# Mixture of experts: three row blocks gathered together, the residual sum in the tile loop, results scattered straight to the output

## Chip, cores and metric

One core of one Trainium2 chip. The metric is device time in microseconds of one execution of the whole program, as a median of several runs.

## What is computed

Two transformer-like layers on a state x of 4 x 1024 tokens with 256 features, all in float32. The change touches only the last step of the second layer, a mixture of eight experts of which each token uses the best one:

```python
h = _layernorm(x) * (1 + cb) + sb            # per batch row: cb, sb, gb
x = x + gb * _L1_ffn_ref(h, ...)

# _L1_ffn_ref, with 4096 tokens n, 8 experts e
gates = softmax((x @ w_red) @ wg_n.T)
scores, idx = max(gates), argmax(gates)
h = gelu((x @ W1[idx]) + b1[idx])            # 256 -> 512
o = (h @ W2[idx]) + b2[idx]                  # 512 -> 256
return o * scores[:, None]
```

## The kernel before, in words

`c.X`, [128 x 32 x 256], holds the whole state in SBUF, 32 tiles of 128 tokens. `c.rows1[:, b, 5, :]` holds the gate vector gb of batch row b, repeated on all partitions; rows 3 and 4 hold sb and 1 + cb. `moe` has three blocks. A block ends in a barrier of all engines; each engine goes through a DRAIN before it.

**Routing block (L1786).** SyncE loads sixteen weight tiles, ScalarE the two biases. In eight groups q of four tiles, VectorE takes the statistics of the state (L1935, L1941), GpSimd the power for the reciprocal deviation (L1818, L1820), ScalarE normalizes (L1850), VectorE multiplies and adds (L1956, L1959) into `hrow`, TensorE transposes and forms the logits (L1892, L1900), and SyncE stores each group of `hrow` to `h_dram` (L1797). Then VectorE alone works through the assignment of tokens to experts: the score of each token (L2000, L2001), the counts, then each token's place. The tokens are sorted by expert into NT = 39 tiles of 128 places, of which 896 places are padding. The outcome is `token_in` (which row each place reads), `token_out` (which row it writes; padding writes to rows past the end of the 4096) and `expert` (one per tile). The last instruction is L2050.

**Tile loop (L2078).** GpSimd gathers a tile of rows from `h_dram` by `token_in` into one of three `hs` buffers (L2085), and scatters each finished `ys` tile to `y_dram` by `token_out` (L2095). Its order of work is: gathers 0 to 2, and then, for each n, gather n+3 and scatter n. Per tile n, TensorE transposes `a` (L2134), turns the `hs` of tile n+2 (L2116), multiplies tile n+1 with W1 (L2123, `go_up`), and multiplies tile n with W2 (L2142). VectorE adds b1 to tile n+1 (L2187, `add_b1`), then b2 to tile n (L2196) into `ys`; ScalarE copies the transposes out of PSUM (L2157, L2165) and does the GELU (L2161). SyncE counts landed scatters and so frees `ys` buffers (L2103).

**Last block (L2207).** SyncE loads y back in token order in four pieces (L2235). VectorE multiplies each tile by its score and by gb (L2226), GpSimd and VectorE in turn add the result to the state (L2213), and SyncE stores the eight groups to `out` (L2239).

Of the kernel before, what the change touches and what calls it, by code (L numbers as in the profile page):

```python
# [1702 lines left out]
def moe(c, out):  # L1703
# [3 lines left out]
    h_dram = nc.dram_tensor("h_dram", (TILES * P, DM), F32, kind="Internal").ap()  # L1707

    y_dram = nc.dram_tensor("y_dram", ((TILES + NT) * P, DM), F32, kind="Internal").ap()
    sem = lambda n: c.sem("moe_" + n)  # L1710
    with ExitStack() as own:
# [8 lines left out]
        score = sb("score", [P, TILES])  # L1720
# [3 lines left out]
        with ExitStack() as st:  # L1724
# [23 lines left out]
            tile_no = sb1("tile_no", [P, NT])  # L1748
            mx = sb1("mx", [P, TILES])
# [30 lines left out]
            inv_ready, invs_ready, tokens_ready = sem("inv"), sem("invs"), sem("tokens")  # L1780
            QS = 2 * B

# [3 lines left out]
            with nc.Block() as block:  # L1786

                @block.sync
                def _(sp):
# [5 lines left out]
                    for q in range(QS):  # L1795
                        sp.wait_ge(rows_ready, q + 1)
                        sp.dma_start(h_dram[q * TJ * P:(q + 1) * TJ * P, :].rearrange("(t p) n -> p t n", p=P),  # L1797
                                     rows_of(q)).then_inc(h_stored, 16)
                    sp.wait_ge(h_stored, 16 * QS)

                @block.gpsimd
                def _(pool):
# [27 lines left out]
                    pool.iota(number[:], pattern=[[P, TILES]], base=1, channel_multiplier=1,  # L1830
# [7 lines left out]
                def _(act):  # L1838
# [34 lines left out]
                    act.activation(W, W, ACT.Exp).then_inc(exp_ready, 1)  # L1873

# [53 lines left out]
                def _(dve):  # L1928
# [72 lines left out]
                    order.then(dve.reciprocal(score[:], tmp[:]))  # L2001
# [50 lines left out]

        with ExitStack() as st:
            sb2 = lambda name, shape, dt=F32: c.sb(name, shape, dt, ctx=st)
            hs = sb2("hs", [P, 3, DM])
# [3 lines left out]
            ys = sb2("ys", [P, 3, DM])  # L2059
            tp = c.ps("tp2", [P, 2, 512], ctx=st)  # L2060
# [3 lines left out]
            hs_loaded = [sem(f"hs_loaded{i}") for i in range(3)]  # L2064
            ys_stored = [sem(f"ys_stored{i}") for i in range(3)]
            tp_ready, hsT_ready, up_ready, up_free = sem("tp2"), sem("hsT"), sem("up"), sem("up_free")
            ys_free = sem("ys_free")
            a_ready, ap_ready, aT_ready, dn_ready, ys_ready = sem("a"), sem("ap"), sem("aT"), sem("dn"), sem("ys")

            def tiles(eng, do_tile):  # L2070

                with eng.Fori(0, NT // 6) as i6:
                    for j in range(6):
                        do_tile(i6 * 6 + j, i6 * 2 + j // 3, j)
                for n in range(NT // 6 * 6, NT):
                    do_tile(n, n // 3, n)

            with nc.Block() as block:  # L2078

                @block.gpsimd  # L2080
                def _(pool):

                    def take_in(n):
                        pool.wait_ge(hsT_ready, n + 1)
                        pool.indirect_dma_start(hs[:, n % 3, :], None, h_dram,  # L2085
                                                bass.IndirectOffsetOnAxis(ap=token_in[:, n:n + 1], axis=0)
                                                ).then_inc(hs_loaded[n % 3], 16)

                    for n in range(3):
                        take_in(n)  # L2090
                    for n in range(NT):
                        if n + 3 < NT:
                            take_in(n + 3)
                        pool.wait_ge(ys_ready, n + 1)
                        pool.indirect_dma_start(y_dram, bass.IndirectOffsetOnAxis(ap=token_out[:, n:n + 1], axis=0),  # L2095
                                                ys[:, n % 3, :], None).then_inc(ys_stored[n % 3], 16)
# [9 lines left out]
                def _(pe):  # L2106
# [5 lines left out]
                    def turn_h(n, turn, j):  # L2112

                        pe.wait_ge(hs_loaded[j % 3], turn * 16 + 16)
                        for k in range(KD):
                            last = pe.transpose(tp[:, j % 2, k * P:(k + 1) * P], hs[:, j % 3, k * P:(k + 1) * P], c.ident[:])  # L2116
# [10 lines left out]
                    def do_tile(n, turn, j):  # L2127
# [8 lines left out]
                        if not isinstance(n, int) or n + 2 < NT:  # L2136
                            turn_h(n + 2, turn + (2 + j % 3) // 3, j + 2)
# [39 lines left out]
                def _(dve):  # L2177
# [12 lines left out]
                    def do_tile(n, turn, j):  # L2190
                        if not isinstance(n, int) or n + 1 < NT:
# [4 lines left out]
                        dve.tensor_tensor(ys[:, j % 3, :], dn[:, j % 2, 0:DM], b2[:, bass.ds(e, 1), :].rearrange(  # L2196
                            "p o n -> p (o n)"), ALU.add).then_inc(ys_ready, 1)
# [3 lines left out]


        with ExitStack() as st:
            y = c.sb("y", [P, 2 * B, TJ, DM], ctx=st)
# [116 lines left out]
```

## Time and profile before

| | |
|---|---|
| median of three runs | 1422.9 us (1421.48 to 1424.42) |
| the profiled execution | 1424.01 us |
| its span, first to last instruction | 1422.2 us |
| mean granted TensorE clock | 0.886 of full speed |
| busy share: TensorE, VectorE, ScalarE, GpSimd | 77%, 61%, 40%, 27% |
| `moe`, routing block's first instruction | 1109.57 us |
| tile loop, first gather | 1191.84 us |
| last block, first load of y | 1387.21 us |

Times in the rows below are microseconds from the span's start, and durations are microseconds unless they are marked ns. PE is TensorE's matmuls, PEld its weight loads, DVE is VectorE, ACT ScalarE, POOL GpSimd and SP SyncE; a q behind an engine's name is its queue of instructions that compute nothing. L2116 is line 2116 of the kernel.

### The profile page before, as it was taken

The numbers are of one execution on the slowest core, as the hardware profiler recorded it, in microseconds if no ns is written. First come the engines' busy times: TensorE is split into PE (matmuls) and PEld (weight loads), VectorE is DVE, ScalarE is ACT, GpSimd is POOL, SyncE is SP. The second block draws the span as 40 slices with busy tenths as digits, with TensorE's granted clock in tenths as the row PEclk, the third lists the DMA queues.
The fourth block names the chain that finished last, engine by engine and source line by source line (L and its number), as shares of the span: only waits on it lengthen the run. The fifth ranks groups of instructions, "written<-read, shape, count | busy, mean of one in ns | idle before, by whom it ended". The sixth has DMA issues, their size and how long they took to land. (4 is left out here: it accounts for less than half of the span.)

```text
span 1422.2 us, 23468 instructions
## 1 busy us (share of the span) xinstructions
PE 1089.9 (77%) x9343; PEld 892.4 (63%) x9344; DVE 864.0 (61%) x1458; ACT 568.1 (40%) x934; POOL 388.9 (27%) x291
## 2 busy tenths in 40 slices
PE   6979988979937766566994776666799575999970
PEld 5658878979913755455993375555699474666640
DVE  6677736476485599845547569984654763222217
ACT  6556504335224434334552443433555331333320
POOL 1000001040144268800102326880100211444422
PEclk9999997999969979988997898998899656999995
DMA  7040011000000000001000000000100840111117
GB/s 256 2 125 1 1 44 50 1 0 2 1 0 0 14 20 24 10 0 64 1 1 1 0 16 21 21 10 1 63 1 1 287 157 15 59 59 59 57 40 236
DMA packets 44344, 61.18 MB, mean 43 GB/s; under 512 B 5380, under 2 KB 36884, under 8 KB 43988
## 3 DMA queue, kind: packets, MB, share of 16 engines
q1 hardware_dynamic: 39160, 45.39, 9.7%
q0 software_dynamic: 3744, 10.23, 2.3%
q10 hardware_dynamic: 1344, 4.19, 0.8%
q8 instruction: 70, 1.15, 0.3%
q14 instruction: 26, 0.21, 0.0%
HBM read 42.07 MB, written 13.53 MB: 39 GB/s over the span
## 5 line engine op out<-in xcount | busy, mean ns | idle before, releaser
L1141 ACT COPY at_area<-at_work 128x512 f32<-128x512 f32 (+1 forms) x144 | 98.7, 733 | 95.5 <-PE at_work L1241 42.0
L1117 POOL TENSOR_TENSOR at_Vbd<-at_area,maskV 128x2048 f32<-128x2048 f32 x32 | 117.4, 3672 | 34.1 <-DVE at_T L1420 34.1
L52 DVE TENSOR_TENSOR ml_rT<-ml_r_in,ml_rT 128x512 fp32r<-128x512 f32 x64 | 44.2, 691 | 89.9 <-ACT ml_r_in L1553 89.7
L1282 PE MATMUL at_work<-at_Kbd,at_Qs 32*32 32x128 f32 x2048 | 50.5, 306 | 55.0 <-DVE at_T L1414 51.4
L2187 DVE TENSOR_TENSOR moe_a<-moe_up,moe_b 128x512 f32<-128x512 f32 x39 | 27.0, 692 | 102.8 <-PE moe_up L2123 102.8
L1282 PEld LDWEIGHTS at_work<-at_Kbd,at_Qs 32*32 32x32 f32 x2048 | 40.4, 114 | 63.8 <-issue 60.3
L1164 ACT ACTIVATE at_T<-at_T 128x1024 f32<-128x1024 f32 x32 | 33.8, 1057 | 112.2 <-DVE at_T L1420 112.2
L1552 ACT ACTIVATE ml_rT<-ml_f,cols 128x512 fp32r<-128x512 f32 x64 | 44.3, 692 | 85.3 <-PE ml_f L47 85.3
L2123 PE MATMUL moe_up<-moe_w,moe_hsT 128*128 x156 | 77.6, 621 | 0.4 <-issue 0.4
L2142 PEld LDWEIGHTS moe_dn<-moe_w,moe_aT 128*128 128x128 f32 x312 | 59.2, 190 | 25.2 <-issue 19.2
L2142 PE MATMUL moe_dn<-moe_w,moe_aT 128*128 x312 | 73.8, 379 | 0.8 <-ACT moe_aT L2165 0.8
L1241 PE MATMUL at_work<-w_qk,at_area 128*128 128x512 f32 x128 | 66.5, 679 | 9.6 <-ACT at_area L1137 9.6
L45 PE MATMUL ml_f<-ml_w,ml_rT 128*128 128x256 f32 x256 | 71.7, 280 | 0.0
L46 PE MATMUL ml_f<-ml_w,ml_rT 128*128 128x256 f32 x256 | 71.1, 278 | 0.0
L47 PE MATMUL ml_f<-ml_w,ml_rT 128*128 128x256 f32 x256 | 71.0, 277 | 0.0
L2095 POOL DMA_INDIRECT y_dram<-moe_ys,moe_token_out x39 | 38.5, 988 | 100.1 <-DVE moe_ys L2196 100.1
L1109 POOL TENSOR_TENSOR at_area<-at_T,at_Z 128x1024 f32<-128x1024 f32 x32 | 61.2, 1912 | 17.1 <-DVE at_Z L1430 17.1
L45 PE MATMUL ffn_gp<-ffn_hT,ffn_w 128*128 128x256 f32 x192 | 56.5, 294 | 10.4 <-DVE ffn_hT L52 10.4
L45 PE MATMUL ml_f<-ml_hT,ml_w 128*128 128x512 f32 x128 | 51.9, 405 | 9.2 <-DVE ml_hT L52 9.2
L2161 ACT ACTIVATE moe_a<-moe_a 128x512 f32<-128x512 f32 x39 | 24.5, 629 | 84.4 <-DVE moe_a L2187 84.4
L46 PE MATMUL ffn_gp<-ffn_hT,ffn_w 128*128 128x256 f32 x192 | 55.6, 290 | 0.0
L47 PE MATMUL ffn_gp<-ffn_hT,ffn_w 128*128 128x256 f32 x192 | 55.5, 289 | 0.0
(318 smaller groups left out, 3222.5 us busy)
## 6 DMA issues: line engine op xcount, KB each, us to landing
moe_w<-in_moe_w SPq DMA_DIRECT2D x16, 512.0 KB, 10.6
at_Kbd<-at_area SPq DMA_DIRECT2D x128, 32.0 KB, 1.8
ml_w_in<-in_w SPq DMA_DIRECT2D x4, 1024.0 KB, 6.7
h_dram<-moe_hrow SPq DMA_DIRECT2D x8, 512.0 KB, 7.7
moe_y<-y_dram SPq DMA_DIRECT2D x4, 1024.0 KB, 9.6
out<-X SPq DMA_DIRECT2D x8, 512.0 KB, 2.9
X<-in_x SPq DMA_DIRECT2D x6, 512.0 KB, 9.6
rows<-mod_rows_dram SPq DMA_DIRECT2D x1, 3072.0 KB, 10.5
```

The source lines that it names most:

```text
L45: pe.matmul(out, lhs[0], rhs[0], start=start, stop=False)
L46: pe.matmul(out, lhs[0], rhs[1], start=False, stop=False)
L47: return pe.matmul(out, lhs[1], rhs[0], start=False, stop=stop)
L52: return eng.tensor_tensor(low, x, high.bitcast(F32), ALU.subtract)
L1109: pool.tensor_tensor(PN[:, s].rearrange("p k n a -> p n k a"), T[:, s].rearrange("p n (k a) -> p n k a", k=2), Z[:, s].unsqueeze(2).unsque ...
L1117: pool.tensor_tensor(Vbd[:, s].rearrange("p t (G d) -> p t G d", d=DV), VT[:, i, :, :].unsqueeze(2).broadcast_to([P, TH, G8, DV]), c.maskV ...
L1141: return act.copy(out, in_)
L1241: last = pe.matmul(work[:, n % 6, :], tok[:, k, t, b, :], c.w_qk[:, k, :], start=(k == 0), stop=(k == KD - 1))
L1282: last = pe.matmul(SC[NH * j:NH * (j + 1), q, g2 * P:(g2 + 1) * P], Qs[rows, s, g, :], Kbd[rows, s, :, g, :], start=True, stop=True)
L1552: act.activation(rT[:, n % RING, 0, :], f1[:, n % 2, :], ACT.Relu, bias=c.cols[:, col:col + 1])
L2123: last = pe.matmul(up[:, j % 2, :], hsT[:, j % 2, k, :], w1[:, bass.ds(e, 1), k, :], start=(k == 0), stop=(k == KD - 1))
L2142: last = pe.matmul(dn[:, j % 2, 0:DM], aT[:, j % 2, m, :], w2[:, bass.ds(e, 1), m, :], start=(m == 0), stop=(m == HM // P - 1))
```

## The change

`h_dram` becomes `row_dram`, 4096 rows of 3 x 256 values: the normalized row, the state's row, and the token's gate row, which is gb times its score. The state is stored next to each store of `hrow`. As soon as the scores are there, ScalarE makes the gate rows, tile by tile, in place of the state in `c.X`, and SyncE stores them. The routing block ends when all three have landed. Rows are now ordered as in the output, so `number` has another pattern. In the loop a gather brings 768 values a row into one of six `hs` buffers; gather n+6 is issued behind scatter n. VectorE adds b2, multiplies by the gate row and adds the state's row, and the tile is scattered to `out` itself; places of padding lie past the bound and are left out. The last block and `y_dram` are gone.

```diff
-    h_dram = nc.dram_tensor("h_dram", (TILES * P, DM), F32, kind="Internal").ap()
-
-    y_dram = nc.dram_tensor("y_dram", ((TILES + NT) * P, DM), F32, kind="Internal").ap()
+
+    row_dram = nc.dram_tensor("row_dram", (TILES * P, 3 * DM), F32, kind="Internal").ap()
+    out_rows = out.rearrange("b s n -> (b s) n")
...
+            def dram_rows(q, part):
+                h, b = q // B, q % B
+                at = b * S + h * TJ * P
+                return row_dram[at:at + TJ * P, part * DM:(part + 1) * DM].rearrange("(t p) n -> p t n", p=P)
...
                     for q in range(QS):
+                        sp.dma_start(dram_rows(q, 1), c.X[:, q * TJ:(q + 1) * TJ, :]).then_inc(x_stored, 16)
                         sp.wait_ge(rows_ready, q + 1)
-                        sp.dma_start(h_dram[q * TJ * P:(q + 1) * TJ * P, :].rearrange("(t p) n -> p t n", p=P),
-                                     rows_of(q)).then_inc(h_stored, 16)
+                        sp.dma_start(dram_rows(q, 0), rows_of(q)).then_inc(h_stored, 16)
+                    for q in range(QS):
+                        sp.wait_ge(g_ready, q + 1)
+                        sp.dma_start(dram_rows(q, 2), c.X[:, q * TJ:(q + 1) * TJ, :]).then_inc(g_stored, 16)
                     sp.wait_ge(h_stored, 16 * QS)
+                    sp.wait_ge(x_stored, 16 * QS)
+                    sp.wait_ge(g_stored, 16 * QS)
...
-                    pool.iota(number[:], pattern=[[P, TILES]], base=1, channel_multiplier=1,
+                    pool.iota(number[:], pattern=[[TJ * P, HALVES], [S, B], [P, TJ]], base=1, channel_multiplier=1,
...
+                    act.wait_ge(score_ready, 1)
+                    act.wait_ge(x_stored, 16 * QS)
+                    for q in range(QS):
+                        for t in range(q * TJ, (q + 1) * TJ):
+                            last = act.activation(c.X[:, t, :], c.rows1[:, q % B, 5, :], ACT.Copy, scale=score[:, t:t + 1])
+                        last.then_inc(g_ready, 1)
...
-                    order.then(dve.reciprocal(score[:], tmp[:]))
+                    dve.reciprocal(score[:], tmp[:]).then_inc(score_ready, 1)
+                    dve.wait_ge(score_ready, 1)
...
+        RING = 6
...
-            hs = sb2("hs", [P, 3, DM])
+            hs = sb2("hs", [P, RING, 3 * DM])
...
                     def take_in(n):
-                        pool.wait_ge(hsT_ready, n + 1)
-                        pool.indirect_dma_start(hs[:, n % 3, :], None, h_dram,
+                        pool.indirect_dma_start(hs[:, n % RING, :], None, row_dram,
                                                 bass.IndirectOffsetOnAxis(ap=token_in[:, n:n + 1], axis=0)
-                                                ).then_inc(hs_loaded[n % 3], 16)
-
-                    for n in range(3):
+                                                ).then_inc(hs_loaded[n % RING], 16)
+
+                    for n in range(RING):
                         take_in(n)
                     for n in range(NT):
-                        if n + 3 < NT:
-                            take_in(n + 3)
                         pool.wait_ge(ys_ready, n + 1)
-                        pool.indirect_dma_start(y_dram, bass.IndirectOffsetOnAxis(ap=token_out[:, n:n + 1], axis=0),
-                                                ys[:, n % 3, :], None).then_inc(ys_stored[n % 3], 16)
+                        pool.indirect_dma_start(out_rows, bass.IndirectOffsetOnAxis(ap=token_out[:, n:n + 1], axis=0),
+                                                ys[:, n % 3, :], None, bounds_check=TILES * P - 1, oob_is_err=False
+                                                ).then_inc(ys_stored[n % 3], 16)
+                        if n + RING < NT:
+                            pool.wait_ge(hsT_ready, n + 4)
+                            take_in(n + RING)
...
-                        dve.tensor_tensor(ys[:, j % 3, :], dn[:, j % 2, 0:DM], b2[:, bass.ds(e, 1), :].rearrange(
-                            "p o n -> p (o n)"), ALU.add).then_inc(ys_ready, 1)
+                        y, row = dn_sum[:, j % 2, :], hs[:, j % RING, :]
+                        dve.tensor_tensor(y, dn[:, j % 2, 0:DM], b2[:, bass.ds(e, 1), :].rearrange(
+                            "p o n -> p (o n)"), ALU.add).then_inc(summed, 1)
+                        dve.wait_ge(summed, n + 1)
+                        dve.tensor_tensor(y, y, row[:, 2 * DM:], ALU.mult).then_inc(gated, 1)
+                        dve.wait_ge(gated, n + 1)
+                        dve.tensor_tensor(ys[:, j % 3, :], y, row[:, DM:2 * DM], ALU.add).then_inc(ys_ready, 1)
...
-        with ExitStack() as st:
-            y = c.sb("y", [P, 2 * B, TJ, DM], ctx=st)
...
```

The rest of the diff takes out the last block and renames the ring's indices; the sum, the product and the sum on VectorE wait on each other through the semaphores `summed` and `gated`.

## Rows read from the trace of the kernel before

**Rows 1.** Windows of the experts' part: busy time, clock, DMA share, GB/s.
```profile
core 0: us, PE busy (x) PEld busy (x) DVE busy (x) ACT busy (x) POOL busy (x), PEclk, DMA share, GB/s
1109.57:1133.49 23.92, 10.80 (x50) 10.15 (x51) 17.33 (x56) 11.08 (x24) 9.10 (x20) 0.50 1.00 361
...
1160.00:1191.00 31.00, 15.24 (x90) 13.99 (x89) 19.88 (x41) 0.63 (x1) 0.00 (x0) 0.61 0.00 0
...
1202.57:1375.31 172.74, 164.69 (x682) 106.86 (x683) 41.99 (x75) 58.40 (x113) 70.56 (x72) 1.00 0.17 55
...
1387.15:1422.20 35.05, 0.00 (x0) 0.00 (x0) 25.98 (x36) 0.00 (x0) 10.04 (x4) 0.50 0.73 239
```
**Rows 2.** The chain that ended last, first and last pieces: start, us, what.
```profile
1387.21 5.56 DMA moe_y<-y_dram
...
1417.69 1.22 DVE X L2213
```
**Rows 3.** SyncE's count of landed scatters, and GpSimd's DRAIN: ns min/median/max, first and last start.
```profile
L2103 SPq EVENT_SEMAPHORE  x39: 17/17/17, 1210.2 to 1382.0; - x39
...
L2078 POOLq DRAIN  x1: 7647/7647/7647, 1379.3 to 1379.3; - x1
```
**Rows 4.** Timeline of TensorE in the loop: start, us, engine, line.
```profile
1206.73 0.65 PE L2134 MATMUL moe_ap<-ident,moe_a 128*128 128x128 f32 x4
...
1210.88 0.65 PE L2134 MATMUL moe_ap<-ident,moe_a 128*128 128x128 f32 x4
...
1216.17 0.65 PE L2134 MATMUL moe_ap<-ident,moe_a 128*128 128x128 f32 x4
...
1371.38 0.65 PE L2134 MATMUL moe_ap<-ident,moe_a 128*128 128x128 f32 x4
...
1375.31 0.65 PE L2134 MATMUL moe_ap<-ident,moe_a 128*128 128x128 f32 x4
```
**Rows 5.** TensorE's wait for gathers in the loop: us in total, times, longest.
```profile
PEld moe_tp L2116 <- DMA moe_hs<-h_dram,moe_token_in: 14.0, 22, 1.1
```
**Rows 6.** A VectorE addition in SBUF, single line: ns min/median/max.
```profile
L1959 DVE TENSOR_TENSOR moe_hrow<-moe_hrow,rows x8: 1224/1224/1225, 1119.8 to 1153.4; 128x1024 f32<-128x1024 f32 x8
```
**Rows 7.** Timeline of VectorE and GpSimd in the tile that starts at 1206.73.
```profile
1207.04 0.42 DVE L2196 TENSOR_TENSOR moe_ys<-moe_dn,moe_b 128x256 f32<-128x256 f32 x1 [1.04 <-PE moe_dn L2142]
...
1207.74 1.01 POOL L2095 DMA_INDIRECT y_dram<-moe_ys,moe_token_out  x1 [10.50 <-DVE moe_ys L2196]
...
1209.46 0.69 DVE L2187 TENSOR_TENSOR moe_a<-moe_up,moe_b 128x512 f32<-128x512 f32 x1 [1.99 <-PE moe_up L2123]
```
**Rows 8.** DMA issues from 1080 on: KB each, median us to landing.
```profile
out<-X SPq DMA_DIRECT2D x8, 512.0 KB, 2.9
...
moe_hs<-h_dram,moe_token_in POOLq DMA_INDIRECT x39, 2.8
```
**Rows 9.** Timeline of GpSimd, the first gathers' issue.
```profile
1193.38 0.95 POOL L2085 DMA_INDIRECT moe_hs<-h_dram,moe_token_in  x1 [0.30 <-issue]
```
**Rows 10.** DMA view of 1133 to 1160 in 40 slices of 0.675 us: busy tenths.
```profile
DMA  9999999999999999999999996059700005960000
```
**Rows 11.** Timeline of VectorE in the routing: the scores, and the last instruction.
```profile
1168.61 0.35 DVE L2001 RECIPROCAL moe_score<-moe_tmp 128x32 f32<-128x32 f32 x1
...
1190.62 0.18 DVE L2050 CAST moe_token_out<-moe_hT 128x39 uint32<-128x39 f32 x1
```
**Rows 12.** ScalarE on 128x256 in SBUF: two groups, and four in a row.
```profile
L1850 ACT ACTIVATE moe_xhat<-X,moe_shift,moe_rs 128x256 f32<-128x256 f32 x32 | 16.5, 589 | 10.8 <-DVE moe_shift L1949 10.8
...
L1160 ACT ACTIVATE at_Qs<-at_area 128x256 f32<-128x256 f32 x32 | 13.1, 417 | 3.0 <-PE at_work L1282 3.0
...
1126.36 2.08 ACT L1850 ACTIVATE moe_xhat<-X,moe_shift,moe_rs 128x256 f32<-128x256 f32 x4 [2.66 <-DVE moe_shift L1949]
```
**Rows 13.** GpSimd and VectorE at the same time, single lines: ns min/median/max.
```profile
L1818 POOL TENSOR_SCALAR moe_ve<-moe_mv x8: 227/228/1111, 1111.5 to 1147.1; 128x4 f32<-128x4 f32 x8
...
L2226 DVE SCALAR_TENSOR_TENSOR moe_y<-moe_y,moe_score,rows x32: 472/477/2560, 1392.8 to 1417.2; 128x256 f32<-128x256 f32 x32
```

More of the change, by code:

```diff
@@ L1719, in moe @@
         expert = sb("expert", [1, NT], U32)
-        score = sb("score", [P, TILES])
         w_loaded = sem("w_loaded")
@@ L1748, in moe @@
             tile_no = sb1("tile_no", [P, NT])
+            score = sb1("score", [P, TILES])
             mx = sb1("mx", [P, TILES])
@@ L1780, in moe @@
             inv_ready, invs_ready, tokens_ready = sem("inv"), sem("invs"), sem("tokens")
+            x_stored, g_ready, g_stored, score_ready = sem("x_stored"), sem("g_ready"), sem("g_stored"), sem("score_ready")
             QS = 2 * B
+            def dram_rows(q, part):
+                h, b = q // B, q % B
+                at = b * S + h * TJ * P
+                return row_dram[at:at + TJ * P, part * DM:(part + 1) * DM].rearrange("(t p) n -> p t n", p=P)
             def rows_of(q):
@@ L2059, in moe @@
             ys = sb2("ys", [P, 3, DM])
+            dn_sum = sb2("dn_sum", [P, 2, DM])
             tp = c.ps("tp2", [P, 2, 512], ctx=st)
@@ L2063, in moe @@
             dn = c.ps("dn", [P, 2, 512], ctx=st)
-            hs_loaded = [sem(f"hs_loaded{i}") for i in range(3)]
+            hs_loaded = [sem(f"hs_loaded{i}") for i in range(RING)]
             ys_stored = [sem(f"ys_stored{i}") for i in range(3)]
             tp_ready, hsT_ready, up_ready, up_free = sem("tp2"), sem("hsT"), sem("up"), sem("up_free")
-            ys_free = sem("ys_free")
+            ys_free, summed, gated = sem("ys_free"), sem("summed"), sem("gated")
             a_ready, ap_ready, aT_ready, dn_ready, ys_ready = sem("a"), sem("ap"), sem("aT"), sem("dn"), sem("ys")
@@ L2073, in tiles @@
                     for j in range(6):
-                        do_tile(i6 * 6 + j, i6 * 2 + j // 3, j)
+                        do_tile(i6 * 6 + j, i6, j)
                 for n in range(NT // 6 * 6, NT):
-                    do_tile(n, n // 3, n)
+                    do_tile(n, n // 6, n % 6)
             with nc.Block() as block:
@@ L2112, in turn_h @@
                     def turn_h(n, turn, j):
-                        pe.wait_ge(hs_loaded[j % 3], turn * 16 + 16)
+                        pe.wait_ge(hs_loaded[j % RING], turn * 16 + 16)
                         for k in range(KD):
-                            last = pe.transpose(tp[:, j % 2, k * P:(k + 1) * P], hs[:, j % 3, k * P:(k + 1) * P], c.ident[:])
+                            last = pe.transpose(tp[:, j % 2, k * P:(k + 1) * P], hs[:, j % RING, k * P:(k + 1) * P], c.ident[:])
                         last.then_inc(tp_ready, 1)
@@ L2136, in do_tile @@
                         if not isinstance(n, int) or n + 2 < NT:
-                            turn_h(n + 2, turn + (2 + j % 3) // 3, j + 2)
+                            turn_h(n + 2, turn + (2 + j) // RING, j + 2)
                         if e_next is not None:
```

32 lines of the change are left out of this document (removed).

## Prediction

> **What bounds the kernel now.** I read the page first, then the windows of its last part, then the chain, then single tiles. The whole change sits in the experts' part, 1109.57 to 1422.20, which is 313 of the span's 1422.2 us; nothing ahead of it moves [rows 1]. The windows cut that part into stages. In the first 24 us the DMA engines are busy throughout, at 361 GB/s, and TensorE works at the lower clock, 0.50; from 1160 to 1191 VectorE works through the routing with no DMA and almost no ScalarE (0.63 us); from 1202.57 to 1375.31 TensorE is busy 164.69 of 172.74 us at the full clock: that is the loop over 39 tiles; and from 1387.15 to 1422.20 no matmul runs at all [rows 1]. The chain of work that ended last lies wholly in that last stretch: a load of y, then VectorE's scaling and additions, the last of which starts at 1417.69 [rows 2]. So there are three things to weigh: the tail of 35 us, the loop, and what fills the gap in the routing.
>
> How the tail begins matters. SyncE has counted the last scatter as landed at 1382.0, yet the barrier opens only at about 1387.1: GpSimd's DRAIN at the block's end, from 1379.3 and 7.65 us long, holds it [rows 3]. The kernel after ends with the same kind of scatter and drain.
>
> In the loop, look at the starts of the four transposes of `a` (L2134), one start a tile. The first is at 1202.57, where the window of the loop begins; the first two intervals are 4.16 and 4.15 us, the third is 5.29 [rows 1, 4]. Over the loop the weight loads of the `hs` transposes (L2116) waited 14.0 us for a gather, 22 times, at most 1.1 [rows 5]. A tile without such a wait takes 4.15 us. There are 38 intervals in 172.74 us; the last, in which neither a next `hs` nor a next `up` is left to turn, takes 3.93 [rows 4]. 37 x 4.15 + 3.93 = 157.5, so the loop is 15.3 us longer than its unwaited tiles make it.
>
> **The change, part by part.** (1) The last block goes: load of y, scaling, addition, store of `out`. The end is then the barrier that now stands at 1387.1 instead of the one at 1422.2: -35.05 us [rows 1, 3]. Bound on the other side: if the new end needs no long drain and follows the landing at 1382.0, the saving is 5.1 us more. I take the row of the drain, since the scatter stays on the same queue.
>
> (2) The last tile gains two VectorE instructions on [128 x 256], both operands in SBUF. The trace has such an addition of 1024 elements at 1.224 us, and the one from PSUM of 256 at 0.42, that is 1.04 ns an element and 0.16 fixed; a source in SBUF changes nothing in this that the rows show, so 0.42 each [rows 6, 7]. With a wait on its own semaphore of about 0.04 each they add 0.93 us ahead of the last scatter. In all tiles but the last they are hidden: the sum with b2 starts at 1207.04 and ends at 1207.46; the two more end at about 1208.4; the next `add_b1` starts at 1209.46 when `up` is ready [rows 7]. The margin is 1.1 us; without it each excess microsecond would be paid 38 times. Scatters start 0.93 later, and nobody waits for them but the ring of three `ys`, which is three tiles deep.
>
> (3) The gather queue. Now gather n+3 is issued behind scatter n-1 and must be there one tile on; that is the late one. After, `hs` has six buffers: gather n+6 is issued behind scatter n and is wanted in tile n+4. In unwaited time, scatter n starts about 1.9 us after tile n+1 does (1207.74 - 1206.73 = 1.0 now, [rows 4, 7], plus 0.93), its gather about 1.3 later, so at +3.2; wanted at 3 x 4.15 + 0.5 = +12.9. Nearly ten microseconds of room against a landing of 2.8 us. The wait of the 22 tiles therefore goes: -15.3 at most, and I take -15.0, as the next limit (TensorE's own work, with the round through VectorE and ScalarE back to the L2134 transposes that fits in it) is what the 4.15 already contains. Lower bound of this gain: none, if each gather takes so long on GpSimd that the queue itself paces the loop (rival B).
>
> (4) Each gather brings 3 KB a row in place of 1 KB, 393 KB in place of 131. The 512 KB stores of `out` land 2.9 us after issue when they have the engines alone, and the gather of 131 KB needs 2.8 [rows 8]. By the loads' 361 GB/s [rows 1] the extra 262 KB cost 0.73 us. That is paid once, before the first tile, since later gathers have the room of (3). The first six are issued 1.25 us apart (0.95 and 0.30 of issue, [rows 9]), and 393 KB at that rate is 1.09 us, so they don't pile up. +0.7 us.
>
> (5) The routing stage. SyncE adds eight stores of `X` between those of `hrow`, 4.2 MB: at 361 GB/s 11.6 us. The DMA engines are busy at nine tenths or more until about 1149.5 and then idle between two bursts until 1158 [rows 10], so with the last two pairs behind the backlog I put the last `X` store at 1163 to 1165. `score` is ready at 1168.96 [rows 11]: about 4 us of room before ScalarE would wait for `x_stored`. Weights stay ahead in the queue. ScalarE then makes 32 products of [128 x 256]. The nearest rows are L1160 (a copy with a constant scale, SBUF to SBUF, 0.42 us) and L1850 (two per-partition operands, 0.589); four of the latter take 2.08 us, so 0.50 apart [rows 12]. 32 of them take 10.7 us (0.42 less 0.085 of overlap) to 16.0; I take 0.45 each, 14.4, ending at 1183.4, at most 1185. The last store of gates lands 2.9 us after its issue: 1186.5, at most 1188.5. The routing on VectorE ends at 1190.80 (L2050, [rows 11]), so this costs nothing, with 2.3 to 4.3 us to spare. If that cover were gone, each microsecond would move the first gather. Behind the new waits in ScalarE's queue stands only the end of the block, and it would be idle there anyway. The changed iota keeps its shape; `token_in` keeps its place.
>
> (6) Scatters go to `out` with a bounds check, and rows of padding are dropped. No row shows that check's price on GpSimd. Between nothing and as much again as the 1.0 us that the instruction takes [rows 7] it is hidden in the loop: two instructions and 0.3 us are 2.3 of 4.15. Only the last tile would show it, up to 1 us; I take 0.
>
> (2) again, beside GpSimd's work. GpSimd's L1818 took 1.11 us beside VectorE's two-input work and 0.23 otherwise; L2226 on VectorE took 2.56 at most with a median of 0.477 while GpSimd added [rows 13]. The old loop's VectorE instructions all read PSUM; the new two don't. But by (2) and (3) GpSimd's pair runs from +1.9 to +4.2 after a tile's start of 4.15 and the two new instructions from +0.8 to +1.7, so they touch at most at an edge, and one full GpSimd instruction of 0.98 would still fit in the margin of 1.1. So 0 in the sum; what it would be otherwise is rival E.
> The rule for this in the Trainium skill ("SBUF — State Buffer", section "Who interferes with whom"): a VectorE instruction with two SBUF inputs and a GpSimd instruction that reads SBUF exclude each other for the whole instruction. By that rule, the 1.11 and the 2.56 above are such blocks, and the trace agrees; whether an indirect DMA's instruction reads SBUF in this sense no row shows.
>
> **Sum.** -35.05 + 0.93 - 15.0 + 0.7 = -48.4 us. The profiled execution took 1424.01 us in all, 1.8 more than its span, and is 1.1 above the median of 1422.9. 1424.0 - 48.4 = 1375.6; on the median's footing 1374.5. I say 1375.
>
> **Rivals.**
> A, the sum above: 62%, with its own range 1371 to 1380.
> B, the gather's cost on GpSimd grows with its bytes: three times 0.97 is 2.9, a tile's queue is 0.28 + 1.0 + 0.3 + 2.9 = 4.5 us, about today's mean of 172.74/38 = 4.55. The ring's 15 us are not had, and some 2 us are added at the start: 1390 to 1393. For it: no row has a gather with larger rows. Against: the instruction names as many rows as before, and a scatter and a gather, in opposite directions, cost nearly the same. 8%.
> C, the gates come last in the routing stage: products at the full 0.59 without overlap (18.9 us), or `X` landing only at 1172, or both (1172 + 18.9 + 2.9 = 1193.8), put the last gate store up to 3 us beyond VectorE's 1190.8: 1376 to 1379. 15%.
> D, the long drain isn't there after the last scatter: 1369 to 1371. 8%.
> E, the exclusion on the SBUF port strikes every tile: both new instructions wait out a GpSimd instruction of 0.98, VectorE's chain ends 0.9 us after `up` is ready, and 38 tiles pay 0.9: +34, so 1409. Against: in unwaited tiles the two don't meet. 4%. It is the rule of the Trainium skill named above, if the two kept meeting.
> F, the other side: GpSimd's queue becomes the bound outright. With the ring's 15 us gone, 34 are left of the gain; the two indirect instructions would have to take more than 4.55 + 34/39 = 5.4 us a tile to give them back; scatter and gather each at 3 x 0.98 with their gaps make 6.5, so 1424 - 34 + 39 x 1.95, about 1466. Nothing in the trace points to it but the missing rows of (4) and (6). 2%.
> The last 1% is no difference.
>
> **How the numbers follow.** The range takes in A, C and D: 1369 to 1385, the upper end with the bounds of (5) and (6) together and part of the ring's gain missing; B, E and F are left out. Three runs of before lie within 0.2% of one another, which is about what can be told from no change. Faster by over 0.2% in A to E: 97%; within 0.2%: 1%; slower: 2%.
>
> **What would show it.** Right: no matmul-free stretch of 35 us at the end; the last scatter followed by a GpSimd DRAIN of about 7 us; L2134 starts 4.15 us apart all through, with no wait on the gather but at the start; VectorE idle still before `add_b1`; gather instructions at 0.97 us landing in about 3.5; the last gate store landed before VectorE's last routing instruction ends. Wrong: gathers of 2 to 3 us on GpSimd (B, F); a wait at the routing block's end on gate stores (C); VectorE's products at 1 us or more (E).

## The result and the profile after

The changed kernel takes 1379.3 us, the median of four runs (1378.15 to 1382.84), against 1423.2 before. The ratio is 0.9697, with a 95% interval of 0.9676 to 0.9717: 43.9 us less, where 48 were forecast and 1369 to 1385 was the range. On a second occasion, five runs gave 1380.9 and a ratio of 0.9702 (0.9689 to 0.9715). The ratio is always to the kernel before, run on the same occasion.

The windows of the experts' part in the profiled execution (1382.84 us, span 1381.0), cut at the same events as [rows 1]; the columns are theirs too:

```profile
1137.10:1163.70 26.60, 26.60 (x129) 26.60 (x129) 17.46 (x38) 15.61 (x29) 4.52 (x7) 0.50 1.08 379
1163.70:1194.71 31.01, 15.12 (x89) 13.88 (x89) 20.05 (x41) 13.51 (x33) 0.00 (x0) 0.61 0.53 178
1194.71:1208.40 13.69, 5.13 (x8) 1.76 (x8) 0.69 (x1) 2.66 (x4) 5.97 (x6) 0.51 0.53 173
1208.40:1367.67 159.27, 159.27 (x682) 107.74 (x683) 73.48 (x149) 56.34 (x113) 69.53 (x70) 0.99 0.35 108
1367.67:1381.00 13.33, 2.64 (x13) 1.85 (x12) 2.54 (x6) 0.58 (x1) 1.96 (x2) 0.81 0.01 0
```

Three things are to be seen. The last 35 us window of [rows 1] has no counterpart: 13.33 us behind the last L2155 transposes (L2134 before) the kernel is over. The loop takes 159.27 us in place of 172.74, and TensorE is busy in all of it. And the gates' work (the gate rows), 13.51 us of ScalarE and half of the DMA time from 1163.70 on, stands inside a routing stage that is as long as it was, 31.0 us.

TensorE's timeline, the four transposes that begin each tile, gives the other side of [rows 4]:

```profile
1208.40 1.11 PE L2155 MATMUL moe_ap<-ident,moe_a 128*128 128x128 f32 x4 [1.56 <-ACT moe_a L2182]
...
1214.36 0.65 PE L2155 MATMUL moe_ap<-ident,moe_a 128*128 128x128 f32 x4
...
1363.74 0.65 PE L2155 MATMUL moe_ap<-ident,moe_a 128*128 128x128 f32 x4
...
1367.67 0.65 PE L2155 MATMUL moe_ap<-ident,moe_a 128*128 128x128 f32 x4
```

From 1214.36 to 1363.74 are 36 intervals, 4.15 each; the last is 3.93, as before. But the first is 5.96, where the kernel before has 4.16 (from 1202.57 to the first line of [rows 4]): there TensorE's clock still stood at its lower level. The start is the part that went worse than forecast. The timelines of GpSimd and TensorE show it, single lines:

```profile
1195.60 1.24 POOL L2104 DMA_INDIRECT moe_hs<-row_dram,moe_token_in  x1 [43.57 <-POOLq L1792]
...
1200.08 0.66 PE L2137 MATMUL moe_tp<-ident,moe_hs 128*128 128x128 f32 x2 [6.54 <-DMA moe_hs<-row_dram,moe_token_in]
...
1201.97 0.69 PE L2137 MATMUL moe_tp<-ident,moe_hs 128*128 128x128 f32 x2 [1.24 <-DMA moe_hs<-row_dram,moe_token_in]
...
1203.06 3.78 PE L2144 MATMUL moe_up<-moe_w,moe_hsT 128*128 x4 [0.40 <-ACT moe_hsT L2178]
```

The first gather is used 4.5 us after its start and the second, issued at 1197.14, 4.8 after; before it was 3.1 and 2.8. The first W1 product takes 3.78 us here, for four matmuls at the lower clock, and it did so in the kernel before too:

```profile
1197.23 3.78 PE L2123 MATMUL moe_up<-moe_w,moe_hsT 128*128 x4 [0.38 <-issue]
```

There the clock was up again by the first `a` transposes; here it was not. While the six gathers are on their way the DMA engines are busy at 0.9 of their time (last column but one of the windows; in the kernel before it was at most 0.33):

```profile
1200.00:1202.00 2.00, 0.69 (x3) 0.32 (x3) 0.00 (x0) 0.37 (x1) 1.54 (x2) 0.50 0.94 329
1202.00:1204.00 2.00, 1.60 (x3) 0.77 (x4) 0.00 (x0) 1.28 (x2) 0.95 (x1) 0.50 0.89 301
```

The views of single lines, for the gather, VectorE's two new instructions, the gates and GpSimd's DRAIN (ns min/median/max):

```profile
L2104 POOL DMA_INDIRECT moe_hs<-row_dram,moe_token_in x39: 946/975/1237, 1195.6 to 1350.9; - x39
...
DMA to landing us min/median/max: 3.7/3.9/4.8
...
L2221 DVE TENSOR_TENSOR moe_dn_sum<-moe_dn_sum,moe_hs x39: 424/425/426, 1215.1 to 1371.7; 128x256 f32<-128x256 f32 x39
...
L2223 DVE TENSOR_TENSOR moe_ys<-moe_dn_sum,moe_hs x39: 424/424/426, 1215.6 to 1372.1; 128x256 f32<-128x256 f32 x39
...
L1889 ACT ACTIVATE X<-rows,moe_score x32: 491/492/507, 1172.6 to 1185.0; 128x256 f32<-128x256 f32 x32
...
L1792 SPq COMPARE_BRANCH  x1: 38/38/38, 1188.5 to 1188.5; - x1
...
L2098 POOLq DRAIN  x1: 7643/7643/7643, 1373.1 to 1373.1; - x1
```

A gather three times as large takes GpSimd no longer, 0.975 us. It lands after 3.9 us at the median, against 2.8 in [rows 8]. SyncE passed its wait for the last gate store at 1188.5, 6 us before the routing's last instruction on VectorE (1194.36 to 1194.54).

Stretch by stretch, from the two profiled executions:

| stretch | before | after | difference | forecast |
|---|---|---|---|---|
| experts' first instruction to L2050 (after: L2068) | 81.0 | 81.2 | +0.1 | 0 |
| from there to the first `a` transposes | 12.0 | 14.0 | +2.1 | +0.7 |
| loop, first to last `a` transposes | 172.7 | 159.3 | -13.5 | -15.0 |
| last `a` transposes to the span's end | 46.9 | 13.3 | -33.6 | -34.1 |
| sum | | | -44.8 | -48.4 |

What lies ahead of the experts' part is the same code, and its end moved by itself: the experts began at 1109.6 in the profile before and at 1113.2 in this one. Over the other profiled executions of this study's kernels, all with the same code there, it lay between 1108.4 and 1115.5. So differences of a few microseconds between whole times are not read below; stretches inside one trace are.

### The profile page after: what moved, and what is told of

Read it like the earlier page. It is cut to its first block and busy times, and to the rows that moved or that the text cites. A ratio compares the mean times of both kernels' runs of the same rounds, so it can differ in the third digit from the quotient of the medians.

```text
span 1381.0 us, 23565 instructions
## 1 busy us (share of the span) xinstructions
PE 1083.5 (78%) x9343; PEld 893.2 (65%) x9344; DVE 871.5 (63%) x1500; ACT 578.2 (42%) x966; POOL 379.9 (28%) x287
## 5 line engine op out<-in xcount | busy, mean ns | idle before, releaser
L45 PE MATMUL ffn_gp<-ffn_hT,ffn_w 128*128 128x256 f32 x192 | 57.3, 298 | 10.5 <-DVE ffn_hT L52 10.5
L2112 POOL DMA_INDIRECT out<-moe_ys,moe_token_out x39 | 39.4, 1009 | 89.7 <-DVE moe_ys L2223 89.7
L2208 DVE TENSOR_TENSOR moe_a<-moe_up,moe_b 128x512 f32<-128x512 f32 x39 | 27.0, 692 | 57.4 <-PE moe_up L2144 57.4
L695 ACT ACTIVATE ffn_G<-ffn_gp,cols 128x256 f32<-128x256 f32 x72 | 30.2, 471 | 63.4 <-PE ffn_gp L47 63.4
L46 PE MATMUL ffn_gp<-ffn_hT,ffn_w 128*128 128x256 f32 x192 | 56.2, 293 | 0.0
```

The source lines that it names most:

```text
L45: pe.matmul(out, lhs[0], rhs[0], start=start, stop=False)
L46: pe.matmul(out, lhs[0], rhs[1], start=False, stop=False)
```

## Experiments

**The ring alone.** The kernel before, with six buffers for its 1 KB rows:

```diff
-            hs = sb2("hs", [P, 3, DM])
+            RING = 6
+            hs = sb2("hs", [P, RING, DM])
...
-                        pool.wait_ge(hsT_ready, n + 1)
-                        pool.indirect_dma_start(hs[:, n % 3, :], None, h_dram,
+                        if n >= RING:
+                            pool.wait_ge(hsT_ready, n - 2)
+                        pool.indirect_dma_start(hs[:, n % RING, :], None, h_dram,
...
-                        if n + 3 < NT:
-                            take_in(n + 3)
+                        if n + RING < NT:
+                            take_in(n + RING)
```

> The kernel before with one part of the change, the ring of six gather buffers (rows still of 1 KB, last block kept). Theory: the gathers came too late in 22 of 38 tiles, and depth alone cures it: first gather to first product as before, every interval of the L2134 transposes 4.15 us, loop 157 to 158 us in place of 172.7, no wait for a gather behind the first two, so 15 us less, 1408. Rival: the depth is worth nothing by itself and the loop of the changed kernel is shorter for another reason (order of scatter and gather): 1423.

1413.2 us where the kernel before took 1427.5 beside it, a ratio of 0.9894 (0.9868 to 0.9920), which is -15.1 us by the ratio and -14.3 by the medians. TensorE's timeline of it:

```profile
1208.75 1.11 PE L2136 MATMUL moe_ap<-ident,moe_a 128*128 128x128 f32 x4 [1.56 <-ACT moe_a L2163]
...
1214.28 0.65 PE L2136 MATMUL moe_ap<-ident,moe_a 128*128 128x128 f32 x4
1218.43 0.65 PE L2136 MATMUL moe_ap<-ident,moe_a 128*128 128x128 f32 x4
```

All intervals behind the first are 4.15, and the loop takes 158.8 us. The only waits for a gather are those of the first two, and the gathers still land after 2.8. So the loop's gain is the ring's, and wider rows and the work moved to VectorE neither add to it nor take from it. The first interval is 5.53 here, although the gathers came as promptly as before: a late clock isn't the large gathers' doing alone.

**Three buffers in the changed kernel.** `RING = 3`, with the indices to match.

> The changed kernel with three gather buffers in place of six. A buffer now also holds the state and gate rows until VectorE has used them, so gather n+3 can't start before tile n is finished. Theory: it is issued 3.8 us into a tile, lands at 7.7, and was wanted at 0.5 of the same tile; intervals of 11.7 us in place of 4.15, more where the clock falls in the gaps: 36 x 7.5 = 270 us more, 1650, up to 1800. Rival: the gather costs each tile only its own landing of 3.9 us, 1520.

1718.7 us, a single run, within the forecast of 1650 to 1800. TensorE's timeline of it:

```profile
1406.93 0.69 PE L2137 MATMUL moe_tp<-ident,moe_hs 128*128 128x128 f32 x2 [7.08 <-DMA moe_hs<-row_dram,moe_token_in]
...
1420.70 0.69 PE L2137 MATMUL moe_tp<-ident,moe_hs 128*128 128x128 f32 x2 [7.23 <-DMA moe_hs<-row_dram,moe_token_in]
```

This tile takes 13.8 us, with some 7 of it spent waiting for the gather; over the loop an interval averages 13.6, where I had put 11.7, and the granted clock is 0.74 from 1500 to 1600. A buffer that carries the state and the gate until VectorE's last sum is held longer. Without the deeper ring this change would have made the kernel some 290 us slower than the one before.

**The cover of the gates.** 32 more products on ScalarE, into `hrow` once that is stored:

```diff
+                    act.wait_ge(h_stored, 16 * QS)
+                    for t in range(TILES):
+                        act.activation(hrow[:, t, :], c.rows1[:, t // TJ % B, 5, :], ACT.Copy, scale=score[:, t:t + 1])
                     act.wait_ge(x_stored, 16 * QS)
```

> The changed kernel with 32 more products on ScalarE ahead of those of the gates (into a buffer that is no longer read; the result is the same). Theory: the gates are covered by the routing on VectorE with 6.1 us to spare (last gate store landed at 1188.5, barrier at 1194.6). 32 more at 0.40 are 12.9 us, so the routing block ends 6.8 us later and the time is 1386. Rival 1: something else than VectorE already holds the block's end, so all 12.9 us show, 1392. Rival 2: more room than that, 1379.

ScalarE's timeline shows both sets, and GpSimd's first gather follows them:

```profile
1170.64 12.87 ACT L1888 ACTIVATE moe_hrow<-rows,moe_score 128x256 f32<-128x256 f32 x32 [2.54 <-DVE moe_score L2021]
1183.41 12.86 ACT L1892 ACTIVATE X<-rows,moe_score 128x256 f32<-128x256 f32 x32
...
1200.49 1.24 POOL L2107 DMA_INDIRECT moe_hs<-row_dram,moe_token_in  x1 [50.42 <-POOLq L1792]
```

The routing's last instruction starts at 1192.3, so the gather comes 8.2 us behind it, where it was 1.2: 7.0 of the 12.9 us show, 5.9 were covered. That fits the 6 us read from the trace. The median of 1384.8 (0.9698, 0.9673 to 0.9724) doesn't resolve it: that ratio is the changed kernel's own, measured on other occasions, while the traced stretch from L2068's counterpart to the end is 193.3 us against 186.6. Beside `no_bound` (below), measured on the same occasion, the median is 4.1 us higher.

**The two new instructions on VectorE.** Four more of their kind per tile:

```diff
                         dve.wait_ge(gated, n + 1)
+                        for i in range(4):
+                            dve.tensor_tensor(extra[:], y, row[:, DM:2 * DM], ALU.add).then_inc(more, 1)
+                            dve.wait_ge(more, n * 4 + i + 1)
```

> The changed kernel with four more additions on [128 x 256] on VectorE in each tile, each waiting on its own semaphore, between the product and the last sum (their results are not used, the output stays). Theory: VectorE idles 1.08 us ahead of each add of b1, the room in which the change's own two instructions lie hidden; 4 x 0.46 = 1.84 us overrun it by 0.76, paid in each of 37 tiles, so loop intervals 4.9 in place of 4.15 and 28 us more, 1408. Rival 1: something absorbs it too, 1380. Rival 2: VectorE and GpSimd now meet on the SBUF port and each blocks the other, intervals of 5.4 or more, 1427.

1408.1 us, as forecast; the ratio is 0.9878 (0.9858 to 0.9897). Behind the first, the intervals average 4.84, where 4.9 was forecast. Most are 4.5 to 5.1, a few are 5.3 to 5.4; why they alternate stays open. VectorE's and GpSimd's timelines:

```profile
1302.00 0.69 DVE L2209 TENSOR_TENSOR moe_a<-moe_up,moe_b 128x512 f32<-128x512 f32 x1 [0.52 <-issue]
1303.26 0.42 DVE L2219 TENSOR_TENSOR moe_dn_sum<-moe_dn,moe_b 128x256 f32<-128x256 f32 x1 [0.56 <-PE moe_dn L2164]
1303.71 0.43 DVE L2222 TENSOR_TENSOR moe_dn_sum<-moe_dn_sum,moe_hs 128x256 f32<-128x256 f32 x1
```
```profile
1303.64 0.97 POOL L2105 DMA_INDIRECT moe_hs<-row_dram,moe_token_in  x1 [0.30 <-issue]
```

In the changed kernel `add_b1` (L2208 there) waited 1.08 us for TensorE:

```profile
1362.32 0.69 DVE L2208 TENSOR_TENSOR moe_a<-moe_up,moe_b 128x512 f32<-128x512 f32 x1 [1.08 <-PE moe_up L2144]
```

Here, in 34 of 39 instances, it no longer waits for TensorE: the 0.52 of idle time ahead of it ends with "issue", in VectorE's own queue, where the load of the expert's number stands ahead of it (0.30 us, and register operations). So not all of the 1.08 us of idle time was room for work. So the cover was real, and so was its limit. The other finding is in the last two lines. L2222, the product with both sources in SBUF, runs inside GpSimd's gather, and each takes its usual time, 0.43 and 0.97. Rival 2 is out: of all 39 instances of L2222 and all 156 of the added instructions the longest took 427 ns.

**The bounds check.** The scatter goes, without a bound, into an internal tensor with room for the padding, and the gate rows are stored to the output in the middle of the loop, so its output is not the layer's:

```diff
-                        pool.indirect_dma_start(out_rows, bass.IndirectOffsetOnAxis(ap=token_out[:, n:n + 1], axis=0),
-                                                ys[:, n % 3, :], None, bounds_check=TILES * P - 1, oob_is_err=False
+                        pool.indirect_dma_start(y_dram, bass.IndirectOffsetOnAxis(ap=token_out[:, n:n + 1], axis=0),
+                                                ys[:, n % 3, :], None
```

> The changed kernel with the scatter unbounded and into an internal tensor that has room for the padding; the output gets the gate rows instead, stored in the middle of the loop, so it isn't the reference's. Theory: the bounds check costs a register move and 0.5 us ahead of each scatter (0.80 us from the end of VectorE's last addition to GpSimd's start, against 0.28 before), seen only once at the end: gap back at 0.28, time 0.5 us less, 1378.8. Rival: the gap comes from VectorE's SBUF sources or from the ring and stays 0.80.

The last sum and scatter, first in the changed kernel's timeline, then in this one's:

```profile
1372.13 0.42 DVE L2223 TENSOR_TENSOR moe_ys<-moe_dn_sum,moe_hs 128x256 f32<-128x256 f32 x1
1373.35 0.98 POOL L2112 DMA_INDIRECT out<-moe_ys,moe_token_out  x1 [2.25 <-DVE moe_ys L2223]
```
```profile
1367.18 0.42 DVE L2227 TENSOR_TENSOR moe_ys<-moe_dn_sum,moe_hs 128x256 f32<-128x256 f32 x1
1367.89 0.97 POOL L2112 DMA_INDIRECT y_dram<-moe_ys,moe_token_out  x1 [2.26 <-DVE moe_ys L2227]
```

0.80 us from the sum's end to the scatter with the check, 0.29 without. So 0.5 us stand ahead of the instruction, of which GpSimd's queue shows a MOVE of 29 ns. The edit changes the target together with the check, from `out` to an internal tensor, so that the 0.5 us belong to the check is likely but not shown apart. The time, 1380.8 (0.9677, 0.9651 to 0.9703), can't show half a microsecond.

**The DRAIN.** Two kernels: GpSimd waits for the last scatters to land before it leaves the block (`pool_waits`), or writes eight values a partition behind the last scatter (`pool_memset`).

```diff
+                    for i in range(3):
+                        pool.wait_ge(ys_stored[i], 16 * (NT // 3))
```

> The changed kernel with GpSimd waiting for all scatters to land before it leaves the block. Theory: the DRAIN of 7.64 us behind the last scatter waits for something that runs from the scatter's issue, 6.5 us on, so a wait of 1.4 us in front of it is swallowed: DRAIN 1.4 to 2 us shorter, time the same. Rival: the DRAIN is work of its own that starts when GpSimd gets there: as long as it was counted from the wait's end, 1.5 to 2.4 us more in all.

```diff
+                    pool.memset(last_word[:], 0.0)
```

> The changed kernel with one small memset on GpSimd behind the last scatter. The DRAIN behind a scatter takes 6.4 us of its own whenever GpSimd gets there. Theory: it belongs to the indirect DMA, whatever follows it: end as before, 7.4 us after the last scatter's start. Rival: the 6.4 us depend on the last instruction being an indirect DMA (the DRAIN behind plain instructions took 1 to 3 us), and the kernel ends up to 5 us earlier.

The block's end in `pool_waits`, whose last scatter starts at 1371.15, and in `pool_memset`, whose last starts at 1365.60:

```profile
L2098 POOLq DRAIN  x1: 6435/6435/6435, 1373.5 to 1373.5; - x1
```
```profile
1366.57 0.13 POOL L2119 MEMSET moe_last_word<- 128x8 f32 x1
...
L2099 POOLq DRAIN  x1: 7738/7738/7738, 1365.4 to 1365.4; - x1
```

In `pool_waits` the DRAIN ends at 1379.9, 8.8 us behind the last scatter's start, against 7.4 in the changed kernel. The DRAIN is 6.4 us from when GpSimd gets there, after the last scatter has landed, so it doesn't wait for the landing; my theory fell and the rival held. In the changed kernel the 7.64 us contain 1.2 until the scatter's instruction is done. The memset ran at once and changed nothing: the DRAIN ends at 1373.1, 7.5 us behind the scatter. What those 6.4 us do is open. The times (1381.9, ratio 0.9708, 0.9693 to 0.9724; and 1377.1, 0.9669, 0.9646 to 0.9692) agree within their intervals with the changed kernel's.

**The start.** `after_again` is the changed kernel once more. `split` gathers the first two tiles' normalized rows alone, 1 KB each. `warm` and `warm_through` are meant to keep TensorE busy until the gathers land, and `split_and_warm` does both; `busy(n)` stands for n transposes of the identity into `dn[:, 1]`.

> The changed kernel itself, beside the kernel before on the same chip, as the footing of the three that follow. Stretches counted from the last routing instruction on VectorE should repeat: first gather 1.2 us on, first W1 product 8.5 to 8.7, loop intervals 4.15 but the first, and the routing block as long as before. Only the stretch ahead of the experts may differ by a few us, as it did between the profiled executions so far. Ratio to before 0.970 (an upstream shift is in neither).

```diff
+                    for i in range(18):
+                        pe.transpose(dn[:, 1, 0:P], c.ident[:], c.ident[:])
                     turn_h(0, 0, 0)
```

> The changed kernel with 18 transposes of the identity (into an unused half of a PSUM tile) while TensorE waits for the first gather; the result is the same. Theory: the granted clock of 0.50 from 1196 to 1212 follows from TensorE's idle time behind the routing; kept busy from the barrier to the gather it stays at the upper level, the first four W1 products take 1.9 us in place of 3.78 and the first interval 4.15 in place of 5.96: 3.5 us less, 1375.8. Rival: the clock falls all the same, or 18 transposes are too short a cover: 1379.

```diff
+                    busy(38)
                     turn_h(0, 0, 0)
+                    busy(10)
                     turn_h(1, 0, 1)
```

> The changed kernel with 38 transposes of the identity ahead of the first tile's and 10 between the first and the second. Eighteen took only 2.16 us at the full clock and it then fell at 1203, while TensorE waited on. Theory: the clock fell because TensorE went idle again for 2.9 and 1.5 us; with those gaps filled it stays at 1.00, the first W1 products take 1.9 us in place of 3.78 and the first interval 4.15 in place of 5.9: 3.6 us less than the changed kernel. Rival: it falls whatever is done there, 0.

```diff
-                    for n in range(RING):
+                    for i in range(2):
+                        pool.indirect_dma_start(first[:, i, :], None, row_dram.rearrange("r (c n) -> (r c) n", n=DM),
+                                                bass.IndirectOffsetOnAxis(ap=token_first[:, i:i + 1], axis=0)
+                                                ).then_inc(first_loaded[i], 16)
+                    for n in (2, 0, 1, 3, 4, 5):
                         take_in(n)
```

TensorE turns tiles 0 and 1 from `first`, VectorE waits for their full rows ahead of its product, and one more VectorE instruction of 0.16 us in the routing makes the row numbers `token_first`.

> The changed kernel with the normalized rows of tiles 0 and 1 gathered alone first (1 KB a row, two gathers more), the full rows behind them. Theory: the start is 2.1 us later than in the kernel before because the first two gathers carry three times the bytes (landing after 4.5 and 4.8 us in place of 3.1 and 2.8); with 1 KB rows the first W1 product starts 6.6 us after the last routing instruction again in place of 8.6, so 2 us less, less 0.1 for an instruction more in the routing. Rival: the wider row_dram or the stores just before it slow the first gathers, and the product stays at 8.6.

> The changed kernel with both repairs of its start: the first two tiles' normalized rows gathered alone, and 30 and 4 transposes of the identity to keep TensorE busy until they land. Theory: split takes 2.0 us off and the kept clock 1.8 or more (both measured alone), and they add up: from the last routing instruction to the first `a` transposes 9.8 to 10.2 us in place of 13 to 14, ratio to before 0.967. Rival: they overlap, and it is no faster than either alone, 0.9685.

From the start of the routing's last instruction, in us (the instruction for `token_first` stands ahead of it and isn't counted); the ratio is to the kernel before:

| kernel | first W1 product | first `a` transposes | first interval | ratio (95%) |
|---|---|---|---|---|
| before | 6.6 | 12.0 | 4.16 | |
| changed | 8.7 | 14.0 | 5.96 | 0.9697 (0.9676 to 0.9717) |
| `after_again` | 8.5 | 13.2 | 4.17 | 0.9702 (0.9689 to 0.9715) |
| `warm` | 8.6 | 13.9 | 5.89 | 0.9659 (0.9621 to 0.9697) |
| `warm_through` | 8.2 | 11.8 | 4.15 | 0.9686 (0.9673 to 0.9699) |
| `split` | 6.6 | 12.0 | 4.16 | 0.9684 (0.9667 to 0.9701) |
| `split_and_warm` | 6.7 | 10.2 | 4.16 | 0.9658 (0.9640 to 0.9676) |

`after_again` is the same code as the changed kernel. In its TensorE timeline the clock rises inside the first product, 3.19 us, and the first interval is short:

```profile
1203.68 3.19 PE L2144 MATMUL moe_up<-moe_w,moe_hsT 128*128 x4 [0.38 <-issue]
...
1212.59 0.64 PE L2155 MATMUL moe_ap<-ident,moe_a 128*128 128x128 f32 x4
```

With 1 KB rows the product is back at 6.6: the 2.1 us were the bytes of the first two gathers, and neither the wider tensor nor the stores ahead of it. `warm` failed: its median is 1381.5 us, and the rival held. Its windows, those of `warm_through` and those of `split_and_warm`, in this order (columns of [rows 1]):

```profile
1198.00:1200.00 2.00, 0.36 (x4) 0.12 (x2) 0.00 (x0) 0.00 (x0) 1.39 (x3) 1.00 0.44 123
1200.00:1202.00 2.00, 0.44 (x2) 0.20 (x2) 0.00 (x0) 0.24 (x1) 1.63 (x2) 1.00 0.80 247
1202.00:1204.00 2.00, 0.69 (x2) 0.29 (x2) 0.00 (x0) 0.22 (x2) 1.46 (x2) 0.73 0.94 320
1204.00:1206.00 2.00, 1.71 (x2) 0.84 (x3) 0.00 (x0) 1.56 (x2) 0.44 (x1) 0.50 1.02 344
```
```profile
1194.00:1196.00 2.00, 2.00 (x12) 2.00 (x11) 0.00 (x0) 0.00 (x0) 1.24 (x1) 0.50 0.00 0
1196.00:1198.00 2.00, 2.00 (x14) 2.00 (x13) 0.00 (x0) 0.00 (x0) 1.70 (x2) 0.69 0.65 192
1198.00:1200.00 2.00, 2.00 (x21) 2.00 (x20) 0.00 (x0) 0.03 (x1) 1.39 (x3) 1.00 0.88 292
```
```profile
1198.00:1200.00 2.00, 1.29 (x8) 0.84 (x8) 0.00 (x0) 0.37 (x1) 1.68 (x2) 1.00 0.55 112
1200.00:1202.00 2.00, 1.37 (x4) 0.68 (x4) 0.00 (x0) 1.66 (x2) 1.39 (x3) 1.00 0.68 203
```

In `warm`, eighteen transposes lasted 2.16 us; TensorE then stood for most of 1198 to 1203, and the clock fell from 1.00 to 0.50 just as the real products came. `warm_through` worked, but not as expected: after 1.31 us without work the clock fell to 0.50 all the same, while the transposes ran, and it was back at 1.00 before the first gather landed. In `split_and_warm`, with 1.38 us without work at the same place, it stayed at 1.00 throughout. In both, the four W1 products take 1.98 us in place of 3.78. What tips the clock in the one and not in the other is open.

The two repairs add up in the stretch up to the first `a` transposes: 10.2 us against 14.0 or 13.2. From the routing's last instruction to the end, `split_and_warm` takes 181.1 us, 2.8 less than `after_again` and 5.5 less than the first profile of the changed kernel. The whole times don't resolve that. `split` and `warm_through` have medians 1.3 and 2.1 us below `after_again`'s, measured on the same occasion, with overlapping intervals. `split_and_warm`'s interval lies below `after_again`'s, but they were measured on different occasions, and beside it on its own occasion `pool_memset`, the changed kernel with one tiny instruction more, had a median of 1377.1 against 1376.8 and a ratio of 0.9669 against 0.9658. So the gain of the two repairs is shown in the traces' stretches only. `warm`'s own low ratio has a wide interval and no stretch to back it.

## Why the prediction was right, step by step

- **(1) The last block.** Right, and for the reason given: the matmul-free 35 us are gone and the end still waits for GpSimd's DRAIN (7.64 us, after 7.65). The stretch behind the last `a` transposes shrank by 33.6 for 34.1 forecast. Rival D is out.
- **(2) Two instructions on VectorE.** Right: 0.425 us each, hidden, and 1.08 us are left ahead of `add_b1` (forecast 1.1). `dve_four_more` shows how little room is left: of the 1.84 us that it adds to a tile, 0.69 show in the interval. Rival E is out.
- **(3) The ring.** Right: `ring6_alone` gives -15.1 for -15.0. In the profiled execution of the changed kernel 1.8 of it went on the first interval, at the lower clock; in `after_again` the loop takes 157.4 us, -15.4. The forecast sign "4.15 us apart all through" missed the first interval.
- **(4) Larger gathers.** Right in kind, too small: +0.7 forecast, +2.1 measured until the first product. I let the extra bytes pass at 361 GB/s, 0.73 us, and expected a landing of about 3.5 us. Each gather's landing grew by 1.1 us at the median, to 3.9, also in the loop where no other gather runs beside it, and the first two by 1.4 and 2.0. At the start six large gathers are issued together, and the windows show the DMA engines at 0.94 and 0.89 of their time from 1200 to 1204, so "they don't pile up" did not hold. This is the term that was mis-sized, and it accounts for 1.4 of the 3.6 us by which the stretches missed.
- **The clock.** This step is missing from my sum. I took the first tile's 4.16 for granted. Whether the clock is up by then varies between executions of the same code (5.96 and 4.17 above). That the larger gathers cause it is not shown, since `ring6_alone` had 5.53 too. It costs 1.8 us in the profiled execution.
- **(5) The routing stage.** Right: covered, with 6 us to spare instead of 2.3 to 4.3, since a product took 0.402 us apart and not 0.45. Rival C forecast 1376 to 1379, which the time of 1379.3 could not tell from rival A's range; it is the trace that puts C out.
- **(6) The bounds check.** Between the bounds: 0.5 us, where I took 0 (check and target together, see above).
- **Rivals B and F.** Both are out. GpSimd's cost of a gather didn't move, a median of 0.975 us for 0.970, with three times the bytes.

The terms that missed, the gathers, the clock and the bounds check, all cost more than I had put. The range held because its upper end left room for other causes, a late gate store and a part of the ring's gain missing; that this room sufficed for the ones that came is in part luck.

The stretches sum to -44.8 against -48.4, and the medians differ by -43.9. The last 0.9 us are less than what the part ahead of the experts moves between executions, and aren't explained further.

## What to carry to other kernels

A last pass that only scales, adds and stores can ride along in a loop that another engine bounds, if the operands come with the loop's own gather; look for the idle time ahead of the next instruction on the engine that will do it, here 2 us, of which half was used, and some 0.5 of the rest was taken by the engine's own queue. A buffer that carries such operands is held until the end of the tile, so its ring has to grow with it: three deep the kernel was some 290 us slower than before the change, six deep the ring also cured a stall that was there before. The larger gathers were free in this loop and paid at its first tile; fetching what the first product needs by itself took that back.

## What the runs showed of the hardware

- In these kernels GpSimd's DRAIN at the end of the block with the indirect DMAs took 6.4 us of its own, whether it came at once (7.64 with the instruction's remaining 1.2) or after the data had landed (6.435), and a memset in between didn't help. In blocks without them it took 1.1 to 2.6 us.
- The indirect scatter with a bounds check, to `out`, started 0.80 us behind the sum that releases it; without one, to an internal tensor, 0.29.
- An indirect gather of 128 rows took GpSimd a median of 0.970 us for rows of 1 KB and 0.975 for rows of 3 KB, and landed after 2.8 and 3.9 us.
- VectorE's instructions with both sources in SBUF and GpSimd's indirect gathers ran at the same time at their usual durations, 0.43 and 0.97 us, in `dve_four_more`. The Trainium skill ("SBUF — State Buffer", section "Who interferes with whom") says that such a VectorE instruction contends only with GpSimd's reads of SBUF, and infers that descriptor generation isn't one of those; this trace agrees. [rows 13] showed the contention with GpSimd's arithmetic.
- TensorE's granted clock was back near 1.00, 2.4 GHz, by the end of the routing and stood at 0.50, 1.2 GHz, when the first W1 product began in every one of these traces that left TensorE idle until the first gather. It stayed at 1.00 in `split_and_warm`; in `warm_through` it fell to 0.50 while the filling transposes ran and rose again within 4 us. When it rose again varied between executions of the same code.
